# A two-layer attention and expert-MLP kernel: issue orders, PSUM banks and engine assignments behind the projections rearranged

## The edit

- **Turns**: queries and keys are turned into the score banks SC(t, 0) and SC(t, 1) instead of G(t) and H(t); the causal rows filled ahead of the scores are those of half 1 instead of half 0, and that step now waits for the value blocks (vb_r).
- **Copies**: of the turned probabilities, half 0 is copied by ACT and half 1 by DVE (before, all by ACT). The residual scaling goes from ACT to POOL. The context's division is one DVE instruction instead of two.
- **Dense halves**: the dense product of a tile is made in two halves by expert, each in a bank of its own, so that the first sum can start after the first half.
- **Cross blocks**: the key blocks go from ACT (four copies) to DVE (one product for each tile), the value blocks from DVE to ACT; their products are split in two calls and use banks SC(1, 0), SC(1, 1).
- **Order**: calls on all five engines from the projections on, and the chunk loads from the third waiting one on, are in another order. The matmuls, their data and the number of idle products stay the same, except for the dense halves.

```diff
+        def dense_bank(t, e):
+            return H(t) if e == 0 else G(t)
+
         def scatter_bank(t):
...
         SC0, P0T, GM, XT, Q0 = SC(0, 0), SC(0, 1), SC(1, 0), SC(1, 1), H(1)
-        CK, CV = SC(0, 0), SC(0, 1)
+        CK, CV = SC(1, 0), SC(1, 1)
         FEW, FEW_NORM = SC(0, 0), SC(1, 1)
...
             load_chunk(8)
+            load_chunk(12)
             load_chunk(9)
-            load_chunk(12)
+            load_chunk(10)
+            load_chunk(13)
             load_chunk(14)
-            load_chunk(10)
             load_chunk(11)
-            load_chunk(13)
             for t in range(NT):
...
-            def ck_blocks():
-                act.wait_ge(ck_mm, 1)
-                for m in range(4):
-                    last = copy(ckblk[:, m, :], ps[:, CK, 0:TOK], consts[:, 2 + m:3 + m])
-                last.then_inc(ck_r, 1)
+            def cv_blocks():
+                act.wait_ge(ck_mm, 2)
+                cv = ps[:, CV, 0:TOK].rearrange("p (t h e c) -> p t h e c", t=NT, h=PAIRS, e=2)
+                for b in range(2):
+                    for e in range(2):
+                        last = copy(cvblk[64 * e:64 * e + 64, :, b, :, e * CHD:(e + 1) * CHD],
+                                    cv[64 * b:64 * b + 64, :, :, e, :])
+                last.then_inc(cv_r, 1)
...
                 copy(trig_s[:, t], trig[:, :, :], rms[:, 1, t:t + 1]).then_inc(trigs_r, 1)
-
-            def residual(t):
-
-                act.wait_ge(rms_r[0], t + 1)
-                copy(res[:, t, 0:D], res[:, t, 0:D], rms[:, 0, t:t + 1]).then_inc(x1_r, 1)
...
                 act.wait_ge(qt_mm, t + 1)
-                copy(q_t[:, t, :, :], ps[:, G(t), 0:2 * P]).then_inc(qt_r, 1)
+                copy(q_t[:, t, :, :], ps[:, SC(t, 0), 0:2 * P]).then_inc(qt_r, 1)
...
-            def probs_t_out(t, k, c):
-                act.wait_ge(pt_mm[k], 2 * t + c + 1)
-                copy(sm[:, t, c, :], ps[:, SC(t, c), :]).then_inc(pt_r[k], 1)
+            def probs_t_out(t, k):
+                act.wait_ge(pt_mm[k], 2 * t + 1)
+                copy(sm[:, t, 0, :], ps[:, SC(t, 0), :]).then_inc(pt_r[0], 1)
...
                 act.wait_ge(turned_few_mm, 1)
+                act.wait_ge(ht_mm, 1)
                 copy(scatter[:, :, :], ps[:, H(0), 2 * P:4 * P].rearrange("p (t n) -> p t n", t=NT)).then_inc(scatter_r, 1)
...
             q_out(0)
+            split_chunk(5)
             fill_vblk(1)
             q_out(1)
+            split_chunk(6)
             probs(0, 0, 0)
-            residual(0)
             probs(0, 0, 1)
-            probs_t_out(0, 0, 0)
+            probs_t_out(0, 0)
             probs(1, 0, 0)
-            probs_t_out(0, 0, 1)
             probs(1, 0, 1)
-            probs_t_out(1, 0, 0)
-            probs_t_out(1, 0, 1)
+            split_chunk(8)
+            probs_t_out(1, 0)
+            split_chunk(9)
             ctx_t_out(0)
-            split_chunk(5)
-            split_chunk(8)
-            residual(1)
+            split_chunk(12)
+            split_chunk(10)
             ctx_t_out(1)
-            split_chunk(6)
+            squares_x2(0)
             x2_t_out(0)
-            ck_blocks()
+            cv_blocks()
             cq_out(0)
-            split_chunk(9)
-            squares_x2(0)
+            split_chunk(13)
+            split_chunk(14)
             squares_x2(1)
             x2_t_out(1)
+            cq_out(1)
             probs(0, 1, 0)
-            cq_out(1)
             probs(0, 1, 1)
-            probs_t_out(0, 1, 0)
-            probs_t_out(0, 1, 1)
+            probs_t_out(0, 1)
             probs(1, 1, 0)
             probs(1, 1, 1)
+            split_chunk(11)
             cctx_t_out(0)
-            probs_t_out(1, 1, 0)
-            probs_t_out(1, 1, 1)
+            probs_t_out(1, 1)
+            squares_x3(0)
             mlp_high(0)
-            squares_x3(0)
             cctx_t_out(1)
-            split_chunk(10)
             tanh_part(0, 0)
...
             tanh_part(0, 2)
-            split_chunk(12)
-            tanh_part(1, 0)
             scatter_out()
             split_h(0, 0)
+            tanh_part(1, 0)
             split_h(0, 1)
             tanh_part(1, 1)
-            split_chunk(11)
             split_h(0, 2)
...
             split_h(1, 0)
-            split_chunk(13)
+            split_h(1, 1)
             tanh_part(2, 0)
-            split_h(1, 1)
-            split_chunk(14)
+            split_h(1, 2)
             tanh_part(2, 1)
-            split_h(1, 2)
             split_h(2, 0)
...
             split_h(2, 1)
+            few_high()
             split_h(2, 2)
-            few_high()
...
                 dve.wait_ge(kt_mm, t + 1)
-                k = ps[:, H(t), D:2 * D].rearrange("p (m n) -> p m n", m=2)
+                k = ps[:, SC(t, 1), 0:D].rearrange("p (m n) -> p m n", m=2)
                 dve.tensor_tensor(kblk[:, t], k.unsqueeze(2).to_broadcast([P, 2, 2, P]),
...
                                   half_banks(t, c).rearrange("p j (g s) -> p j g s", s=S), AX_X, ALU.max).then_inc(top_r[k], 1)
+
+            def probs_t_out(t, k):
+                dve.wait_ge(pt_mm[k], 2 * t + 2)
+                dve.tensor_copy(sm[:, t, 1, :], ps[:, SC(t, 1), :]).then_inc(pt_r[1], 1)
...
                 to = to[:, t, :].rearrange("p (h e c) -> p h e c", h=PAIRS, e=2)
-                for e in range(2):
-                    last = dve.tensor_tensor(to[:, :, e, :], pv[:, :, e * width:(e + 1) * width],
-                                             inv[:, t, :, e:e + 1].to_broadcast([P, PAIRS, width]), ALU.mult)
-                last.then_inc(ctx_r[k], 1)
-
-            def cv_blocks():
+                pv = pv[:, :, 0:2 * width].rearrange("p h (e c) -> p h e c", e=2)
+                dve.tensor_tensor(to, pv, inv[:, t, :, :].unsqueeze(3).to_broadcast([P, PAIRS, 2, width]),
+                                  ALU.mult).then_inc(ctx_r[k], 1)
+
+            def ck_blocks(t):
                 dve.wait_ge(ck_mm, 1)
-                cv = ps[:, CV, 0:TOK].rearrange("p (t h e c) -> p t h e c", t=NT, h=PAIRS, e=2)
-                for b in range(2):
-                    for e in range(2):
-                        last = dve.tensor_copy(cvblk[64 * e:64 * e + 64, :, b, :, e * CHD:(e + 1) * CHD],
-                                    cv[64 * b:64 * b + 64, :, :, e, :])
-                last.then_inc(cv_r, 1)
+                dve.tensor_tensor(ckblk[:, :, tile(t)], ps[:, CK, tile(t)].unsqueeze(1).to_broadcast([P, 4, P]),
+                                  consts[:, 2:6].unsqueeze(2).to_broadcast([P, 4, P]), ALU.mult).then_inc(ck_r, 1)
...
                 dve.wait_ge(x1_r, t + 1)
-                dve.wait_ge(dense_mm, t + 1)
+                dve.wait_ge(dense_mm, 2 * t + 1)
                 dve.wait_ge(picks, 1)
-                weighted_sum(res[:, t, 0:D], ps[:, H(t), 0:D], pick[:, 0, t:t + 1], res[:, t, 0:D]).then_inc(x2_v, 1)
+                weighted_sum(res[:, t, 0:D], ps[:, dense_bank(t, 0), 0:D], pick[:, 0, t:t + 1], res[:, t, 0:D]).then_inc(x2_v, 1)
                 dve.wait_ge(x2_v, t + 1)
-                weighted_sum(res[:, t, 0:D], ps[:, H(t), D:2 * D], pick[:, 1, t:t + 1], res[:, t, 0:D]).then_inc(x2_r, 1)
+                dve.wait_ge(dense_mm, 2 * t + 2)
+                weighted_sum(res[:, t, 0:D], ps[:, dense_bank(t, 1), 0:D], pick[:, 1, t:t + 1], res[:, t, 0:D]).then_inc(x2_r, 1)
...
             rotary(1, 0)
+            k_out(1)
             highest(0, 0, 0)
-            k_out(1)
             highest(0, 0, 1)
...
             highest(1, 0, 1)
+            probs_t_out(0, 0)
             context(0, 0)
+            probs_t_out(1, 0)
             ctx_t_low(0)
...
             ctx_t_low(1)
-            cv_blocks()
+            ck_blocks(0)
+            ck_blocks(1)
             add_dense(1)
...
             highest(0, 1, 1)
+            split_left_lo()
             highest(1, 1, 0)
             highest(1, 1, 1)
+            probs_t_out(0, 1)
             context(0, 1)
+            probs_t_out(1, 1)
             add_cross(0)
...
             mlp_low(2)
+            mlp(0, 2)
             few_norm_out()
-            mlp(0, 2)
+            h_low(0, 0)
             mlp(1, 0)
-            h_low(0, 0)
             h_low(0, 1)
...
             h_low(1, 0)
+            h_low(1, 1)
             mlp(2, 0)
-            h_low(1, 1)
-            split_left_lo()
+            h_low(1, 2)
+            add_many(0)
             mlp(2, 1)
-            h_low(1, 2)
+            mlp(2, 2)
             h_low(2, 0)
-            mlp(2, 2)
             h_low(2, 1)
+            few_low()
             h_low(2, 2)
-            add_many(0)
-            few_low()
             add_few(0)
...
                                    ).then_inc(rms_r[1], 1)
+
+            def residual(t):
+
+                pool.wait_ge(rms_r[0], t + 1)
+                pool.tensor_scalar(res[:, t, 0:D], res[:, t, 0:D], rms[:, 0, t:t + 1], None, ALU.mult).then_inc(x1_r, 1)
...
             root_both(1)
+            split_lo(7)
```

(124 more changed lines are left out.)

## The program it belongs to

```python
x = rms_norm(hidden_states, ln_in_w)
mixed = jnp.where(vm, x @ v_qkv, x @ l_qkv)
...
q, k = apply_rotary(q, k, position_ids, l)
ctx = sdpa(q, k, v, causal=True)          # 16 heads of 16
attn_out = jnp.where(vm, ctx @ v_dense, ctx @ l_dense)
hidden_states = residual + attn_out
ci = rms_norm(hidden_states, ln_post_cross_w)
cq = heads(ci @ cq_w, NH, CHD)            # 16 heads of 8
ckv = encoder_outputs @ ckv_w
...
cctx = sdpa(cq, ck, cv, causal=False)
hidden_states = hidden_states + cctx @ cdense_w
mi = rms_norm(hidden_states, ln_post_attn_w)
v_out = jax.nn.silu(mi @ v_gate) * (mi @ v_up) @ v_down
l_out = jax.nn.silu(mi @ l_gate) * (mi @ l_up) @ l_down
hidden_states = hidden_states + jnp.where(vm, v_out, l_out)
```

## The kernel as it stood

| | before |
|---|---|
| median of 3 runs, us | 80.82 (80.77 to 80.9) |
| the profiled execution's own time, us | 81.25 |
| span of its slowest core in the profile, us | 79.1 |
| span of all cores, us | 77.9 to 79.1 |
| PE busy | 71.9 us (91%) |
| ACT busy | 50.3 us (64%) |
| DVE busy | 47.0 us (59%) |
| POOL busy | 33.7 us (43%) |
| granted TensorE clock | 1.0 in every stretch |

### One profiled run, no edit

One profiled execution on the slowest core, in us unless ns is written; L12 is line 12 of the kernel. 1 busy time (PEld: TensorE's weight loads), 2 busy tenths in 40 slices (PEclk: granted clock), 3 DMA queues, 4 the chain that ended last, 5 costly groups with the idle time before them and its releaser, 6 DMA issues.

```text
span 79.1 us, 1742 instructions; the slowest of 8 cores (77.9 to 79.1 us)
## 1 busy us (share of the span) xinstructions
PE 71.9 (91%) x621; PEld 59.7 (75%) x621; DVE 47.0 (59%) x135; ACT 50.3 (64%) x123; POOL 33.7 (43%) x44
## 2 busy tenths in 40 slices
PE   3989499999999988999998799998999999999960
PEld 3977287586897857887896458877898897998950
DVE  2004395899949898603597706334567759996260
ACT  6016433729889996795999895739577699641200
POOL 3900002000194385000391599997951929900000
PEclk9999999999999999999999999999999999999999
DMA  0799999920999502400000004887600000000002
GB/s 0 248 205 184 303 317 304 310 81 8 253 222 303 211 12 24 166 0 0 0 0 0 8 0 104 180 285 204 202 11 0 0 0 0 0 8 0 0 34 98
DMA packets 3321, 8.48 MB, mean 107 GB/s; under 512 B 369, under 2 KB 882, under 8 KB 3314
## 3 DMA queue, kind: packets, MB, share of 16 engines
q1 hardware_dynamic: 3314, 8.38, 36.7%
HBM read 8.12 MB, written 0.26 MB: 106 GB/s over the span
## 4 chain that ended last, share of the span: by engine, by line
PE 73%; DMA 9%; ACT 8%; DVE 4%; SPq 1%; issue 1%; DVEq 0%
PE ps L1059 61%; DMA gxf<-in_gxf 9%; PE ps L1300 6%; ACT w_hi L340 4%; PE ps L1438 3%; ACT ckblk L340 2%; DVE top L772 2%; PE ps L1201 1%; ACT ctx_hi L340 1%; DVE kblk L767 1%; ACT sm L468 1%; DVE y L648 1%; PE ps L1356 1%; SPq L311 1%; ACT res L340 0%
## 5 line engine op out<-in xcount | busy, mean ns | idle before, releaser
L943 POOL TENSOR_TENSOR w_lo<-stage,w_hi 128x1024 fp32r<-128x1024 f32 (+2 forms) x9 | 18.8, 2109 | 12.0 <-ACT w_hi L340 12.0
L1059 PE MATMUL ps<-w_lo 128*128 128x256 f32 x33 | 8.9, 383 | 1.4 <-DVE w_lo L651 1.4
L340 ACT ACTIVATE w_hi<-stage 128x1024 fp32r<-128x1024 f32 (+2 forms) x10 | 9.1, 916 | 0.2 <-DMA stage<-in_w_gu 0.2
L1059 PEld LDWEIGHTS ps<-w_lo 128*128 128x128 f32 x33 | 6.4, 248 | 2.2 <-DVE w_lo L651 1.4
L1059 PE MATMUL ps<-w_hi,t_hi 128*128 x18 | 7.5, 416 | 0.0
L772 DVE TENSOR_REDUCE top<-ps 128x8 fp32r<-128x512 f32 x8 | 5.2, 686 | 3.2 <-PE ps L1059 3.2
L947 POOL TENSOR_TENSOR rms<-mean_sq,minus_half 128x1 f32<-128x1 f32 x6 | 3.4, 561 | 8.8 <-ACT sm L355 6.0
L1059 PE MATMUL ps<-w_lo,t_hi 128*128 x18 | 6.7, 371 | 0.0
L1059 PE MATMUL ps<-qkv_hi,t_hi 128*128 128x512 f32 (+1 forms) x16 | 5.7, 357 | 0.0
L340 ACT ACTIVATE sm<-ps 128x512 f32<-128x512 f32 x8 | 4.7, 599 | 1.4 <-PE ps L1300 1.4
L1059 PE MATMUL ps<-qkv_lo,t_hi 128*128 128x512 f32 (+1 forms) x16 | 5.4, 338 | 0.0
(11 more groups left out here) (215 smaller groups left out, 193.0 us busy)
## 6 DMA issues: line engine op xcount, KB each, us to landing
stage<-in_w_gu SPq DMA_DIRECT2D x4, 512.0 KB, 7.3
stage<-in_w_qkv SPq DMA_DIRECT2D x4, 384.0 KB, 8.9
stage<-in_w_down SPq DMA_DIRECT2D x2, 512.0 KB, 4.8
stage<-in_w_gu SPq DMA_DIRECT2D x2, 352.0 KB, 4.0
stage<-in_w_dense SPq DMA_DIRECT2D x1, 512.0 KB, 11.0
xw<-in_xw SPq DMA_DIRECT2D x1, 384.0 KB, 4.3
w_late<-in_w_late SPq DMA_DIRECT2D x1, 384.0 KB, 7.4
gxf<-in_gxf SPq DMA_DIRECT2D x1, 314.0 KB, 7.1
```

The lines of the kernel that those rows point to most:

```text
L340: return act.activation(out_, in_, ACT.Copy, scale=scale)
L943: pool.tensor_tensor(lo, raw(n), f32(hi), ALU.subtract).then_inc(w_lo_r[n % RING], 1)
L1059: return pe.matmul(o, lhs, rhs, start=start, stop=stop, skip_group_check=True)
```

## Timing with the edit

New time over old: 0.9969, so close to no change.

| | before | after |
|---|---|---|
| median, us | 80.83 (20 runs) | 80.63 (20 runs) |
| ratio after to before | | 0.9969, 95% interval 0.9957 to 0.9982 |
| profiled execution's own time, us | 81.25 | 80.68 |
| span of the slowest core, us | 79.1 | 78.6 |
| PE, ACT, DVE, POOL busy, us | 71.9, 50.3, 47.0, 33.7 | 72.5, 47.4, 50.5, 35.4 |

The change made the kernel 0.31% faster, 0.25 us by the ratio. That small number is a sum of larger ones. One of the 20 executions after, of 83.78 us, ran at a lower granted clock on some cores and is left out of the ratio. The next table cuts PE's work at four matmuls that both programs have, by their start times in the timeline of each core, and ends where PE's last matmul ends; each entry is the median over the eight cores of one profiled execution, and the eight cores of one kernel lie within 0.1 us of each other.

What follows compares the result with a forecast made beforehand. Behind 54 us PE was taken as always busy; ahead of it, as fed by hand-offs through ACT and DVE. The terms -0.2, +0.2, -0.1 and -0.2 sum to -0.3, giving 80.5 us, range 79.5 to 81.6.

Steps and rivals of the forecast that it cites:

- Step: MLP: Behind 54 us, PE always busy: only the scatter matrix's two turns, 0.22 us, leave for a PE wait; -0.2 us.
- Step: self-attention: Two ACT splits delay the first Exp about 1.3 us; moved copies and residual scaling return it: net 0, perhaps +0.2 us.
- Step: cross blocks net 0, dense halves -0.1: Ahead of cross scores: ACT's 1.57 us key blocks leave, value blocks of estimated 1.5 us come; finer dense halves give -0.1 us.
- Step: cross-attention: Cross-attention: work ahead of the first Exp costs, copies moved to DVE give back, a later split costs; net -0.2 us.
- +1.0, -1.2 and +1.05 against 0.9 us of reserve: Cross-attention: splits and second query product +1.0; two copies to DVE -1.2; chunk 11's split +1.05, PE reserve about 0.9 us.
- The rival named for the slower side: POOL's splits and late chunks hold ACT, copies wait: two places, about 0.6 us each, ending at 81.8 us; slower 0.35.

## Afterwards

### Why the prediction came out right, and where its steps did not

The prediction was 80.5 us, faster; the kernel takes 80.63 us at a ratio of 0.9969 (interval 0.9957 to 0.9982). The forecast added up four changes, -0.2, +0.2, -0.1 and -0.2 us, for the MLP, self-attention, the cross blocks with the dense product, and cross-attention. Measured over the same stretches they are -0.42, +0.01, -0.40 and +0.57 us. The errors of the four, -0.22, -0.19, -0.30 and +0.77 us, leave +0.06 us together. That the sum came out is luck.

**Main cause of the measured outcome.** The change gains 0.82 us and gives 0.57 us back. The gains are -0.40 us between the first dense product and the first cross scores, and -0.42 us in the MLP. The loss of 0.57 us lies between the first cross scores and the MLP and comes from one call: DVE makes the low part of the last weight chunk ahead of the maxima of cross-attention's second tile. It takes 2.13 us there, because a subtraction of POOL that began 0.09 us earlier holds it up. With that call alone moved into the MLP, at a time when POOL is idle, the stretch falls from 11.23 to 10.53 us, under the 10.66 us of before, and the time goes to 0.9898 of the kernel before (interval 0.9836 to 0.9961).

**Step: MLP, -0.2 us because the two turns of the scatter matrix leave a stretch in which PE is always busy.** That part held: with the two turns put back the MLP grew by 0.22 us, and the stretch ahead of it stayed at 11.23. The claim that nothing else could be saved there was wrong. It was read from the busy time of PE between 54 and 58 and between 62 and 66 us, and the wait stood at 71.5 us, where PE still reads 3.97 us busy of 4.00: in the kernel before the last hidden part of unit 2 was turned behind a wait of 0.23 us on DVE, and in the changed one it stands behind the down products of unit 1 without one. That fits the other 0.20 us (22.44 to 22.24); it is read from the traces and was not undone by itself. The Trainium skill, on the page "Trainium Kernel Development and Optimization" (section Performance Expectations), calls matmul busy time a bad metric for the distance to the roofline, because matmuls are pipelined; the traces agree, as PE's busy time rose from 71.9 us (621 matmuls in the profile) to 72.5 us (633, the dense product being cut in halves) while the kernel got faster.

**Step: self-attention, +0.2 us at most from two weight splits ahead of the first Exp.** The delay itself was right: from the first causal rows to the first Exp it is 4.10 us instead of 2.94 (+1.16, forecast about 1.3). All of it was given back by the dense product: 10.07 against 10.06 us. The term should have been 0. Which of the moved copies gave it back was not tested.

**Step: cross blocks net 0, dense halves -0.1.** This term was mis-sized. ACT gave up the four copies of cross-attention's key blocks and took on four copies of its value blocks. These were put at 1.5 us, near the 1.57 us of the key blocks; they take 1.13 us. With the blocks put back on their old engines the stretch from the first dense product to the first cross scores grew by 0.27 of the 0.40 us gained. With tile 0's dense product in one piece again it grew by 0.07 us. The remaining 0.06 us was not isolated.

**Step: cross-attention, -0.2 us.** This had the wrong sign: +0.57. The forecast counted ACT and PE, call by call, and left out the call that moved on DVE. It named the second query product and two weight splits ahead of the first cross Exp as the cost. That Exp did come later (2.67 us behind the cross scores instead of 2.00), but with the query product back behind it the Exp was at 2.00 us again and the stretch stayed at 11.23 us; so the two splits (1.14 us, where one of 0.78 us stood before) delayed nothing there. The terms of this step, +1.0, -1.2 and +1.05 against 0.9 us of reserve, add up to about -0.05 and not to -0.2 us. Without the DVE call the stretch is 0.13 us shorter than before. The sum over ACT was near that, though its terms were not measured one by one, and the unpriced call on DVE was the miss: 0.70 us.

**Why that call costs 2.13 us.** Alone it takes 0.69 us. It subtracts two operands in SBUF, and POOL makes the same kind of subtraction for the other chunks: its splits. In the changed kernel POOL's running split, 704 columns wide, began at 44.59 us and took 1.68 us. So it ended near 46.27, and DVE's call, begun at 44.68, ended at 46.81, 0.54 us later. In the kernel before POOL's split ended at 68.58 and DVE's call at 69.13, 0.55 us later. With the call moved into the MLP beside the start of a 2.40 us split it took 2.86 us and ended 0.55 us behind the split. Three ends at the same distance, and a split no longer than elsewhere, show a full stop until POOL's instruction is over, not two engines at half speed. In the other direction POOL's second split took 1.72 us with the call beside it and 1.28 us without: it waits while DVE has its turn. And who is first decides. On one core of the kernel with an undivided dense product for tile 0, DVE's call, at its place ahead of the maxima, began 0.21 us before POOL's split; it took 0.69 us, POOL's split 2.03 us instead of 1.68, and the stretch was 10.82 us instead of 11.23. The Trainium skill, on the page "SBUF — State Buffer" (section Who interferes with whom), states that a DVE instruction with two SBUF inputs contends with a GpSimd instruction that reads SBUF, that the port pair which the two share is an exclusive lock, and that issue order decides who blocks. The traces agree, with the 0.54 and 0.55 us above and with the core on which DVE came first.

**The rival named for the slower side**, late chunks and POOL's splits that hold ACT while other copies wait behind it, 0.6 us in two places, did not come in the changed kernel's trace: the stretches up to the cross scores are 10.07 and 5.01 us. Its mechanism exists in small: on one core each of two variants the last chunk landed late and held ACT, and in the variant with the DVE call moved away, where nothing else differed between the cores, the stretch behind the cross scores was 0.25 us longer there. (The 81.8 us given for it do not follow from its own figures: twice 0.6 us on 80.8 is 82.0.) POOL did hold an engine, but it was DVE, through SBUF and not through a semaphore.

### What to carry to other kernels

Price a moved call at its new place and not at its duration in the old one, and look at which of two engines comes first: a DVE instruction with two SBUF inputs took 0.69 us with POOL idle or when it began first, and up to 2.86 us when it began 0.09 us behind a POOL instruction. Work that is due late belongs where its engine and the one that it shares ports with both have time. When a large reorder moves the total by 0.3%, cut the trace at instructions that both kernels share before believing that little happened; here the stretches were -0.40, +0.57 and -0.42 us, and undoing the one loss took the gain from 0.3% to 1.0% (interval 0.4 to 1.6%).

### What the runs showed of the hardware that was not expected

- The stall of an engine on shared SBUF ports shows as busy time and not as idle time: DVE's row reads 2.13 us (or 2.86) for one 64x512 subtraction that takes 0.69 us alone, with no wait named ahead of it, and the list of waits names only what PE waited for, the maxima behind it (0.3 us).
- ACT's copy of 64 x 128 in a row of four takes 0.28 us (1.13 for four), against 0.39 us for one of 128 x 256 (1.57 for four); on DVE the same four value copies take 1.20 us.
- Scaling the residual, 128 x 256, takes 0.93 us on POOL against 0.51 us on ACT. It cost nothing here, since the stretch up to the dense product stayed at 10.07 us.
